# A decoder layer on one core: projections of single width in the linear attention, doubled afterwards, and another path for key and query parts into the cross attention

### What is the reference?

```python
q = jax.nn.silu(x @ Wq).reshape(b, n, H, HD)
k_raw = (x @ Wk).reshape(b, n, H, HD)
v = (x @ Wv).reshape(b, n, H, HD)
f = jnp.concatenate([jnp.zeros((b, 1, H, HD), jnp.float32), k_raw.astype(jnp.float32)], axis=1)
z = jax.lax.cumlogsumexp(f, axis=1)
log_f = z[:, :-1] - z[:, 1:]
k = jnp.exp(k_raw - z[:, 1:])
q = _lrpe(q, theta)          # [q*cos, q*sin]: a head grows from 16 to 32 columns
k = _lrpe(k, theta)
g = jnp.concatenate([log_f, log_f], axis=-1)
o = _chunk_gla(q, k, v, g)   # decay exp(g), causal within a chunk, state carried between chunks
gate = jax.nn.sigmoid(x @ Wg1 @ Wg2)
o = o * gate
o = o * jax.lax.rsqrt(jnp.mean(o * o, axis=-1, keepdims=True) + EPS) * norm_w
return o @ Wo
...
x = x + _L0_attn_ref(_layernorm(x, axis=-1), ...)
x = x + _L0_xattn_ref(_layernorm(x, axis=-1), ctx_1024, ctx_1024, ...)
x = x + _L0_ffn_ref(_layernorm(x, axis=-1), ...)
```

### What does the change do?

Wq and Wk are laid out with every head's columns once, eight heads to a tile in the order 0, 4, 1, 5, 2, 6, 3, 7, so that keys and queries of 512 rows are two tiles instead of four and a group of 32 partitions holds two heads. The maximum, the exponential, the running sum and the division are done on two tiles, and the result is copied to 32 rows per head by `stream_shuffle`, a VectorE instruction that here writes the 16 rows of one of the two heads twice within their group of 32 partitions (`twice`), once for each half of them. The mean and variance of the next rows use PSUM banks 3 and 4 instead of 7, the root of the output norm has its own tiles, and the order of work in the front is new. In the second block the query parts have two buffers with a semaphore each, three of the key loads and the row of minus ones are issued by ScalarE, the first query loads come after the second store, and the waits for the last stores stand at the start of the next block.

```diff
@@ -147,18 +147,21 @@
                 return a_sems[-1]
 
             rope = sba("rope", [P, N])
-            a_wq = sba("a_wq", [P, KD, 2 * D])
-            a_wk = sba("a_wk", [P, KD, 2 * D])
+            a_wq = sba("a_wq", [P, KD, D])
+            a_wk = sba("a_wk", [P, KD, D])
             a_wv = sba("a_wv", [P, KD, D])
...
             a_nw = sba("a_nw", [P, KD])
-            ek = sba("ek", [P, FT, BLK])
-            zz = sba("zz", [P, FT, BLK])
+            ek = sba("ek", [P, KD, BLK])
+            zz = sba("zz", [P, KD, BLK])
+            lno = sba("lno", [P, BLK])
+            rso = sba("rso", [P, BLK])
+            ekd = sba("ekd", [P, FT, BLK])
             kf = sba("kf", [P, 2, FT, BLK])
             xa = sba("xa", [P, 2, KD, BLK])
...
             kk = sba("kk", [P, KD, KEYP])
             kp = sba("kp", [P, 3, KD, KPART], BF16)
...
-                    act.activation(lnv[:], psum[:, 7, :], ACT.Ln, bias=eps_ln[:, 0:1]).then_inc(s_lnv, 1)
+                    act.activation(lnv[:], psum[:, 4, :], ACT.Ln, bias=eps_ln[:, 0:1]).then_inc(s_lnv, 1)
                     act.wait_ge(s_lnv, b + 1)
-                    if b > 1:
-                        act.wait_ge(s_on, b - 1)
+                    if b > 0:
+                        act.wait_ge(s_xn, b)
                     act.activation(rstd[:], lnv[:], ACT.Exp, scale=-0.5).then_inc(s_rstd, 1)
 
                 def rms(i):
                     act.wait_ge(s_ss, i + 1)
-                    act.activation(lnv[:], psum[:, 0, :], ACT.Ln, bias=eps_rms[:, 0:1]).then_inc(s_lno, 1)
...
 
...
-                def exp_keys(i, f):
...
@@ -364,40 +370,34 @@
                 act.wait_ge(ld_ctx, 16 * 3)
                 context_keys(0)
                 exp_keys(0, 0)
+                context_keys(1)
                 exp_keys(0, 1)
-                context_keys(1)
-                exp_keys(0, 2)
-                exp_keys(0, 3)
                 for i in range(2, NB):
                     context_keys(i)
                 for i in range(NB):
                     more = i + 1 < NB
                     if i > 0:
                         out_squares(i - 1)
+                    exp_queries(i, 0)
+                    exp_queries(i, 1)
                     plain_values(i, 0)
+                    inverse(i, 0)
                     plain_values(i, 1)
+                    inverse(i, 1)
+                    if more:
+                        squares(i + 1)
                     if i > 0:
                         rms(i - 1)
                     gate_low(i)
                     if more:
-                        squares(i + 1)
-                    exp_queries(i, 0)
-                    exp_queries(i, 1)
-                    inverse(i, 0)
-                    if more:
                         deviations(i + 1)
-                    inverse(i, 1)
-                    exp_queries(i, 2)
                     gate_exp(i, 0)
                     gate_exp(i, 1)
-                    inverse(i, 2)
-                    exp_queries(i, 3)
                     gate_log(i)
-                    inverse(i, 3)
                     gate(i)
                     for c in range(NC):
                         turned_keys(i, c)
-                        if more:
+                        if more and c < KD:
                             exp_keys(i + 1, c)
                 out_squares(NB - 1)
...
@@ -427,32 +427,52 @@
                 def carried_sum(i):
                     dve.wait_ge(s_alp, i + 1)
                     if i > 0:
-                        dve.wait_ge(s_zz, FT * i)
+                        dve.wait_ge(s_zz, KD * i)
                     dve.tensor_tensor(z0[:], zz[:, :, BLK - 1], alp[:], ALU.mult).then_inc(s_z0, 1)
                     dve.wait_ge(s_z0, i + 1)
 
+                def doubled_keys(i, f):
+                    t, e = divmod(f, 2)
+                    dve.wait_ge(s_ek, KD * i + t + 1)
+                    if i > 0:
+                        dve.wait_ge(s_kf, FT * (i - 1) + f + 1)
+                    dve.stream_shuffle(ekd[:, f, :], ek[:, t, :], twice[e]).then_inc(s_ekd, 1)
+
                 def key_sums(i, f):
-                    dve.wait_ge(s_ek, FT * i + f + 1)
+                    dve.wait_ge(s_ek, KD * i + f + 1)
                     dve.tensor_tensor_scan(zz[:, f, :], ones[:], ek[:, f, :], z0[:, f:f + 1], ALU.mult, ALU.add).then_inc(s_zz, 1)
 
                 def carried_state(i):
                     if i > 0:
                         dve.wait_ge(s_st, (NC + 1) * i)
-                    dve.tensor_tensor(st8[:, 0], st8[:, 0], alp[:].unsqueeze(2).to_broadcast([P, FT, 64]), ALU.mult).then_inc(s_st, 1)
-
-                def rotated_queries(i, f):
-                    n = FT * i + f + 1
+                    for e in range(2):
+                        dve.stream_shuffle(alpd[:, :, e], alp[:], twice[e]).then_inc(s_ald, 1)
+                    dve.wait_ge(s_ald, 2 * i + 2)
+                    dve.tensor_tensor(st8[:, 0], st8[:, 0], alpd[:].rearrange("p t e -> p (t e)").unsqueeze(2).to_broadcast([P, FT, 64]),
+                                      ALU.mult).then_inc(s_st, 1)
+
+                def divisors(i, t):
+                    n = KD * i + t + 1
                     dve.wait_ge(s_eq, n)
-                    dve.tensor_tensor(qc[:, f, :], psum[:, 1 + f, :], rope[:, i * BLK:(i + 1) * BLK], ALU.mult).then_inc(s_qc, 1)
                     dve.wait_ge(s_zz, n)
-                    dve.scalar_tensor_tensor(out=eq[:, f, :], in0=eq[:, f, :], scalar=1.0, in1=zz[:, f, :],
+                    dve.scalar_tensor_tensor(out=eq[:, t, :], in0=eq[:, t, :], scalar=1.0, in1=zz[:, t, :],
                                              op0=ALU.add, op1=ALU.mult).then_inc(s_rq, 1)
 
-                def scaled_queries(i, f):
-                    n = FT * i + f + 1
+                def scaled_queries(i, t):
+                    n = KD * i + t + 1
                     dve.wait_ge(s_rr, n)
-                    dve.wait_ge(s_qc, n)
-                    dve.tensor_tensor(qc[:, f, :], qc[:, f, :], eq[:, f, :], ALU.mult).then_inc(s_qf, 1)
+                    dve.tensor_tensor(eq[:, t, :], psum[:, 1 + t, :], eq[:, t, :], ALU.mult).then_inc(s_qs, 1)
+
+                def doubled_queries(i, t):
+                    dve.wait_ge(s_qs, KD * i + t + 1)
+                    for e in range(2):
+                        dve.stream_shuffle(qc[:, 2 * t + e, :], eq[:, t, :], twice[e]).then_inc(s_qd, 1)
+
+                def rotated_queries(i, t):
+                    for e in range(2):
+                        f = 2 * t + e
+                        dve.wait_ge(s_qd, FT * i + f + 1)
+                        dve.tensor_tensor(qc[:, f, :], qc[:, f, :], rope[:, i * BLK:(i + 1) * BLK], ALU.mult).then_inc(s_qf, 1)
 
                 def masked(i, c):
...
@@ -512,38 +532,48 @@
                 for k in range(KD):
                     dve.tensor_scalar(a_wos[:, k, :], a_wo[:, k, :], a_nw[:, k:k + 1], None, ALU.mult).then_inc(s_wos, 1)
                 dve.wait_ge(s_wos, 2 + KD)
-                for f in range(FT):
-                    key_maximum(0, f)
-                for i in range(NB):
-                    longest_key(i)
+                key_maximum(0, 0)
+                longest_key(0)
+                key_maximum(0, 1)
+                doubled_keys(0, 0)
+                doubled_keys(0, 1)
+                longest_key(1)
+                doubled_keys(0, 2)
+                doubled_keys(0, 3)
+                longest_key(2)
+                longest_key(3)
                 dve.wait_ge(ld_rope, 16)
                 dve.wait_ge(ld_x, 16)
                 for i in range(NB):
                     more = i + 1 < NB
                     carried_sum(i)
-                    for f in range(FT):
-                        key_sums(i, f)
+                    for t in range(KD):
+                        key_sums(i, t)
+                    divisors(i, 0)
+                    divisors(i, 1)
                     carried_state(i)
+                    if more:
+                        centred(i + 1)
+                    scaled_queries(i, 0)
+                    doubled_queries(i, 0)
+                    scaled_queries(i, 1)
+                    rotated_queries(i, 0)
                     if i > 0:
                         normed(i - 1)
-                    if more:
-                        centred(i + 1)
-                    rotated_queries(i, 0)
+                    doubled_queries(i, 1)
                     rotated_queries(i, 1)
                     if more:
                         normalised(i + 1)
-                    rotated_queries(i, 2)
-                    scaled_queries(i, 0)
-                    scaled_queries(i, 1)
-                    rotated_queries(i, 3)
-                    scaled_queries(i, 2)
-                    scaled_queries(i, 3)
                     if i > 0:
                         residual(i - 1)
                     for c in range(NC):
                         masked(i, c)
                         if more:
```

(133 more changed lines are left out.)

37 lines of the change are left out of this document (16 added, 21 removed).

### Where does the old version spend its time?

One profiled execution on the slowest core, in us unless ns is written; L12 is line 12 of the kernel. 1 busy time (PEld: TensorE's weight loads), 2 busy tenths in 40 slices (PEclk: granted clock), 3 DMA queues, 4 the chain that ended last, 5 costly groups with the idle time before them and its releaser, 6 DMA issues.

```text
span 1402.2 us, 29848 instructions
## 1 busy us (share of the span) xinstructions
PE 1267.3 (90%) x10860; PEld 841.3 (60%) x10860; DVE 441.8 (32%) x842; ACT 688.7 (49%) x1248; POOL 383.9 (27%) x397
## 2 busy tenths in 40 slices
PE   6799998754999999999997089999999999999995
PEld 2365465321333333333332079999999999999995
DVE  3477776533113233233243411111111111111111
ACT  3524533223999899899895023332333332333331
POOL 2232340100000014014014634433334433334431
PEclk9999999976999999999999589999999999999998
DMA  5000000853000010010004255555622732426222
GB/s 227 19 2 19 20 1 20 101 90 96 29 16 22 26 41 14 28 39 14 17 17 181 98 198 174 184 184 171 203 37 37 242 66 36 134 61 217 34 37 75
DMA packets 46736, 113.14 MB, mean 81 GB/s; under 512 B 9185, under 2 KB 32305, under 8 KB 39329
## 3 DMA queue, kind: packets, MB, share of 16 engines
q1 hardware_dynamic: 28290, 87.05, 19.6%
q0 software_dynamic: 18368, 24.98, 9.3%
HBM read 204.50 MB, written 23.07 MB: 162 GB/s over the span
## 4 chain that ended last, share of the span: by engine, by line
PE 67%; ACT 2%; issue 2%; DVE 1%; POOL 1%; DMA 1%; POOLq 0%; DVEq 0%; ACTq 0%
PE psum L1717 20%; PE psum L1725 19%; PE psum L1614 13%; PE psum L1603 12%; ACT pr L1330 2%; PE psum L1708 1%; PE psum L1628 1%; POOL slot_rows L1262 1%; PE psum L1646 0%; PE psum L1637 0%; DMA y_rows<-q_room,idx 0%; DVE rden L1368 0%; DMA q_room<-xn_rows,idx 0%; DMA slots<-slot_rows 0%; DMA slot_rows<-entry,slot_i 0%
## 5 line engine op out<-in xcount | busy, mean ns | idle before, releaser
L1330 ACT ACTIVATE pr<-psum 128x1024 f32<-128x1024 f32 (+1 forms) x416 | 383.4, 1073 | 39.5 <-PE psum L1603 39.4
L1348 ACT ACTIVATE q_room<-psum,arena 128x128 f32<-128x128 f32 x632 | 180.7, 369 | 425.3 <-PE psum L1717 425.3
L1717 PEld LDWEIGHTS psum<-q_room,arena 128*128 128x128 f32 x2528 | 296.5, 193 | 5.8 <-DVE q_room L1561 1.0
L1717 PE MATMUL psum<-q_room,arena 128*128 128x128 f32 x2528 | 297.2, 276 | 1.2 <-DVE q_room L1561 1.2
L1725 PE MATMUL psum<-arena,q_room 128*128 128x256 f32 x1264 | 285.7, 379 | 0.0
L1725 PEld LDWEIGHTS psum<-arena,q_room 128*128 128x128 f32 x1264 | 234.1, 190 | 28.6
L1603 PE MATMUL psum<-q_room,arena 97*32 97x512 bf16 (+1 forms) x3264 | 221.9, 383 | 16.5 <-PEq L1004 16.5
L1614 PE MATMUL psum<-pr,v_pad 128*32 128x512 f32 (+1 forms) x1664 | 223.0, 604 | 2.1 <-ACT pr L1330 1.5
L1282 POOL DMA_INDIRECT y_rows<-q_room,idx x79 | 125.5, 1589 | 303.2 <-DVE q_room L1570 262.1
L1603 PEld LDWEIGHTS psum<-q_room,arena 97*32 97x32 bf16 (+1 forms) x3264 | 96.5, 97 | 180.0 <-issue 137.5
L1568 DVE TENSOR_TENSOR yb<-psum,arena 128x256 f32<-128x256 f32 x79 | 33.6, 425 | 251.9 <-PE psum L1725 251.9
(11 more groups left out here) (211 smaller groups left out, 1006.2 us busy)
## 6 DMA issues: line engine op xcount, KB each, us to landing
arena<-in_f_w_dram SPq DMA_DIRECT2D x81, 1028.0 KB
arena<-in_f_w_dram SPq DMA_DIRECT2D x81, 1024.0 KB
q_room<-q_parts SPq DMA_DIRECT2D x96, 64.0 KB
arena<-k_parts SPq DMA_DIRECT2D x6, 800.5 KB
q_parts<-qp SPq DMA_DIRECT2D x12, 256.0 KB, 2.7
k_parts<-kp SPq DMA_DIRECT2D x12, 208.0 KB, 2.3
y_rows<-ctx_t POOLq DMA_DIRECT2D x4, 512.0 KB, 3.2
xn_rows<-ctx_t POOLq DMA_DIRECT2D x4, 512.0 KB, 3.3
```

Of the source, the lines that this page charges most:

```text
L1330: act.activation(pr[0:rows, step % 3, 2 * e:2 * e + 2, :], psum[0:rows, b:b + 2, :], ACT.Exp).then_inc(s_ex, 1)
L1348: act.activation(hid[:, a, f, :], psum[:, 2 * a + b, (f % 4) * P:(f % 4 + 1) * P], ACT.Gelu, bias=w1[:, a, KD * F + f:KD * F + f + 1]).the ...
L1717: mm = pe.matmul(psum[:, 2 * a + b, (f % 4) * P:(f % 4 + 1) * P], w1[:, a, k * F + f * P:k * F + (f + 1) * P], xgt[:, a, k, :], start=k == ...
```

### What were the times without the change?

| stretch of the span, us | what runs | PE busy | DVE busy | ACT busy | granted clock | DMA share |
|---|---|---|---|---|---|---|
| 0 to 46 | set-up, keys of the first rows, context keys | 32.26 | 11.62 | 15.35 | 0.96 | 0.46 |
| 147 to 198 | one of the four blocks of linear attention | 50.17 | 37.56 | 20.95 | 0.93 | 0.04 |
| 198 to 248 | the last of them | 43.32 | 34.00 | 19.08 | 1.00 | 0.04 |
| 248 to 345 | queries and values of the cross attention | 54.33 | 41.31 | 23.69 | 0.81 | 0.64 |
| 345 to 1402 | cross attention, experts | 992.02 | 243.38 | 568.02 | 0.97 | 0.30 |

### Faster or slower?

Run time went down by 3.7%.

The changed kernel takes 1354.59 us (median of four runs, 1352.4 to 1355.16) against 1406.88 us for the kernel before on the same chips: the ratio is 0.9626, with a 95% interval of 0.9605 to 0.9648. The forecast was 1367 us, with 1352 to 1383 us as its range.

A forecast was written before the change was run, and what follows sets the result against it. TensorE was taken to bound the linear attention, a transfer and issue order the second block. 1408 - 20 (linear attention) - 21 (second block) = 1367 us, with 1352 to 1383 us in 8 of 10 cases.

The forecast's parts named there:

- The linear attention follows TensorE's work: Linear attention: TensorE sets the pace; halved key and query projections take 32 us of its work, of which 20 are credited.
- the chain of exponential, division, shuffle, rotation and mask on VectorE: Linear attention: this chain comes close to TensorE's pace, so only 20 of 32 us are credited, set-up included.
- VectorE's work stays level: Linear attention, per block: lost scans, divisions, maxima and products about offset eight added shuffles, estimated at 0.7 us each.
- The rival of a shuffle four times as dear: Linear attention: eight shuffles of 2.8 us add some 35 us, time near 1422 us; chance of a slower kernel 0.03.
- The second block loses its 15 us wait: Second block: two buffers let rows pass VectorE's 15.02 us wait for the first query store; nearly all 15 us go.
- Query loads ahead of the block's end: Second block's end: earlier query loads and no holding last store cut 16.53 us of idle TensorE; 6 us credited.
- The second queue left at nothing: Second block: whether two queues move the key rows faster was credited with nothing.
- The rest: After the first score: all later work was predicted unchanged.

### Why was the prediction right, and where it was off?

The change made the kernel 52.3 us faster. The main cause is that TensorE, which sets the pace of the linear attention, has half of its key and query projections left: about 30 us. The other 22 us are a wait and late loads that went from the second block. The forecast of 1367 us was 12 us too high, and most of that is one term.

**The linear attention follows TensorE's work (right, sized too low).** The prediction took TensorE as the engine that sets the pace of the linear attention, and the halved key and query projections as 32 us less work. That is the main cause of the measured gain: projection time fell from 64.0 to 30.5 us, and the linear attention ended at 217.3 instead of 248.1 us. Doing each projection twice, with all else of the change left in place, brought its end back to 249.7 us and the kernel to 1381.2 us from 1354.6. The prediction then credited only 20 of the 32 us, because the chain of exponential, division, shuffle, rotation and mask on VectorE would come close to TensorE's pace. This is the step that failed: 30.7 us came back in the profiled run, and 26.7 to 32.8 us by four more kernels with the same linear attention, so the term was 7 to 13 us too small. TensorE's idle time in the linear attention stayed where it was (27.2 us before, 27.7 after, 27.1 to 28.3 in those four), and the scores, which had waited 5.0 us for rotated queries before, no longer waited for them.

**VectorE's work stays level (right).** A shuffle of 512 columns was estimated at 0.7 us, from other passes of 512 columns before (the 16 products of queries and rotation table, L446, took 688 ns each), and took 0.73; VectorE's busy time in the linear attention went from 157.2 to 155.2 us. The concern about its chain was not empty: with every wide shuffle done twice, 23.5 us of extra shuffles, the kernel took 9.9 us more. VectorE had some 2 to 3 us per block of 512 rows left, so it did not cost the 12 us that the prediction withheld; with the extra work it began to hold TensorE up. The rival of a shuffle four times as dear did not come about.

**The second block loses its 15 us wait (right).** The prediction said that VectorE's wait for the first store of query parts, stuck behind the key loads, would go because a second buffer lets the next rows through. It went: the second copy now follows the first by 13.3 us instead of 28.1. Some 2 us came on top that the prediction had no term for: before, TensorE ran at a granted clock of 0.62 behind the wait, and eight matmuls took 5.97 us instead of 3.70. With the key loads put back on one queue and the two buffers kept, the kernel took 1354.05 us, the same; with one buffer and one queue the wait was back at 14.80 us and the kernel took 1375.5 us.

**Query loads ahead of the block's end (right, credited 6 us, about 5 measured).** The first score follows the last copy by 11.7 us instead of 16.8. How this divides is open, for no run took back the early loads or the waits for the last stores alone; in the kernel before, SyncE waited 1.8 us for those stores at the end of the block. What the prediction did not see is that this gain needs the two buffers as well: with one buffer and two queues the last rows waited 7.71 us for a store that stands behind the 24 query loads, and the kernel took 1363.0 us.

**The second queue left at nothing (right for the time, not for the transfer).** It nearly doubles the rate of the key loads, 191 against 111 GB/s over the same 15 us (though 118 against 120 GB/s in the first 10 us), and leaves three of them ahead of the first store instead of six. With two queues and a single buffer, 3.53 us of the 15 us wait were left. With two buffers the second queue found nothing to remove, because the second buffer had done so. Together the block took 75.0 us against 97.0, 22 us where 21 were credited.

**The rest.** After the first score the same matmuls took 3.6 us more in the profiled run of the changed kernel (1060.7 against 1057.1 us); in six variants of it with the same instructions there they took 1055.9 to 1061.1 us. The prediction left this stretch unchanged, and that holds within its spread.

### What carries over to other kernels?

Where one engine is busy through nearly a whole stage, work taken off it can come back almost whole if the next engine's load does not rise, as here (31.3 us less work on TensorE, 30.7 us less time, VectorE level); look at that engine's busy time after the change (155 of 217 us here) before withholding a share for its chain, and test how much more it can take (here about 10 of 20 us). When a store stands behind a long load in one queue, a second buffer for the data that is stored and a second queue for the load are two answers to the same wait: here the second buffer was enough by itself (1354.1 us with it alone) and the second queue nearly so (3.5 us of the wait left), so count the gain once. Before a transfer is moved ahead of a store, see what waits for the stored buffer (7.71 us of waiting here with one buffer, none with two).

### What was not expected of the hardware?

Two queues moved the key rows much faster than one, though the 16 DMA engines showed as fully busy with either (shares of 1.06 and 1.04): 191 GB/s with two queues and 111 GB/s with one over the same 15 us, over 70% more, while a transfer in each of them wrote 16 partitions. The second queue alone did not secure this. In the first 10 us two queues moved 118 GB/s and one moved 120. With the loads dealt differently, both queues at work, the rate was 204 GB/s, fell to 115 about the time when one queue wrote partitions 16 to 31 and the other 48 to 63, and came back to 202 GB/s. That is one stretch of a single run; whether the place of the partitions made the difference is not shown.

Some products of queries and the rotation table, both read from SBUF, took far longer than others, and each of the slow ones ran at least in part beside a GpSimd operation. In the changed kernel they took 673 ns at best and 2269 ns at worst; in the kernel before, the products of the same size from two tiles in SBUF (L455) took 684 to 694 ns. VectorE's and GpSimd's timelines at one such place (start, length):

```profile
52.84 2.85 DVE L475 TENSOR_TENSOR qc<-qc,rope 128x512 f32<-128x512 f32 x2
```

```profile
52.84 2.29 POOL L260 TENSOR_TENSOR kk<-kk,kp 128x832 f32<-128x832 f32 x1
```

Two products took 2.85 us beside a GpSimd operation that itself took 2.29 us, against 1.77 us for it in the kernel before. Over the linear attention the 16 products held VectorE for 18.7 us. What ties the two is not shown: of that pair the first product took 680 ns and the second 2248 ns, and the GpSimd operation ran beside both. No wait of TensorE for these products shows in the linear attention, so the cost did not reach its end.
